# A fused state-space block on eight cores: the decays of a step ahead of b and c's weights, and squares folded on GpSimd

## The chip, the cores and the metric

The kernel runs as one program on the 8 cores of one Trainium2 chip. Every core works alone on its own half of one of four sequences; nothing is exchanged. The metric is the device time of the slowest core, in microseconds. The engines are called PE (TensorE), DVE (VectorE), ACT (ScalarE), POOL (GpSimd) and SP (SyncE, which issues the DMAs). The kernel is written with explicit semaphores: each engine has a list of instructions in program order, and each waits for counts of the others.

## The reference

The input is x, 4 sequences of 512 positions of 512 numbers. Cut to what is computed:

```python
x = x + layernorm(ssm(layernorm(x)))
x = x + layernorm(ffn(layernorm(x)))

def ssm(u):                                  # 128 heads of 64, 8 groups, state of 128
    proj = u @ in_proj_w.T                   # gate 8192 | x, B, C 8192 + 1024 + 1024 | dt 128
    xBC = silu(conv4(xBC) + conv_b)          # causal, 4 taps for each channel
    y = scan(x, dt, A, B, C) + D * x         # y_t = C_t . state_t, state decays by exp(dt * A)
    g = y * silu(gate)
    gg = g.reshape(b, l, 8, 1024)            # 8 groups of 1024 channels
    var = mean(gg * gg, axis=-1)
    g = gg * rsqrt(var + eps) * norm_w
    return g @ out_w.T

def ffn(x):                                  # base linear + top 2 of 8 LoRA experts of rank 16
    ...
```

The scan is computed by chunks: scores C.B times the decays exp(-(cum_i - cum_j)), and a carried state.

## The kernel before, in words

**Tiles.** A core holds 512 positions, of which it puts out the last 256 (BODY, two tiles of 128 positions, BC = 2); the first 256 are there for the state. Channels stand on the 128 partitions. The 8192 channels are 64 tiles of 128 (two heads each), taken two at a time: a *duo* d, 32 in all (ND = 32), four of them to a group (DPG = 4), eight groups.

**Steps.** After a head (normalisation of x, time steps, cumulated decays, first products) there is a loop `for k in STEPS` on every engine, written out by hand for each. In step k, PE does for duo k the turn of the convolved x (`turn`, L525, transposes), the carried state (`carry`, L536 and L542), the product within the chunk (`within`, L553) and with the carried state (`across`, L566); for duo k + 1 the projections of x (`project`, L482, 2 x 12 matmuls of 512 columns) and of the gate; for duo k - 1 the output product (`output`, L581). In steps with k % 4 = 1 it adds b and c of the next group, in steps with k % 4 = 2 the next group's scores and the turn of B, and in steps with k % 4 = 0, last of all, the transposes of the group's squares (`sum_squares`, L642). A turned tile, a projection or such a set of transposes is written to one of four PSUM banks in turn (`add_item`), and the next user of the bank waits until it is read.

**Weights.** Each weight tile comes by DMA into one of five slots of `raw`. ACT copies it to Wc as the high half (`hi_c`, L933), POOL makes the low half, raw minus high (`lo_c`, L1655), and both halves are multiplied. The weights of the output go the same way to Wo, with the low half on DVE (`lo_o`, L1203). A weight tile w stands in slot w % 5 of Wc, in the order of `w_of`.

**ACT** in step k: first tap of x 2k + 2 (`first_tap`, L877), high half of x's weights, first tap of x 2k + 3, `copy_prev` (L926), high half and square of g of duo k - 1 (L985, L1005), `lag` (L912), high half of Wo (L952), `silu_x` (L884), `silu_gate` (L903), high half of the gate's weights, and `decay` of duo k + 1 (L918, an exp over S with a table load ahead of it). DVE multiplies these decays with the scores (`scores`, L1259), does the three other taps of each convolution (`convolve`, L1231), and the state (`advance`, L1247 and L1252).

**The squares.** For each duo, ACT squares g (128 x 512: two channel tiles j by two tiles of positions c), POOL adds the four duos of a group into `ssq` (`sum_squares`, L1706), PE transposes `ssq`, and DVE sums along the row (`mean_squares`, L1326), which gives the sum over the channels of each position. POOL takes the root (`root`, L1675 and L1677), and DVE scales the group's output (`accumulate`, L1338). The last group (7) is done in another way.

What the place of the two parts looks like on ACT, at the end of step k and in PE's list:

```python
                    if is_duo(k + 2):
                        hi_c(w_of("g", k + 2))
                    if bc_of(k + 1) is not None:          # k % 4 == 0
                        hi_c(w_of("b", bc_of(k + 1)))
                    ...
                    decay(k + 1)
```

Of the kernel before, what the change touches and what calls it, by code (L numbers as in the profile page):

```python
# [8 lines left out]
ALU = mybir.AluOpType  # L9
ACT = mybir.ActivationFunctionType  # L10
AX = mybir.AxisListType
# [4 lines left out]
P = 128  # L16
BATCH, SEQ, HID = 4, 512, 512
HALVES = NCORES // BATCH
BODY = SEQ // HALVES
# [9 lines left out]
BC = BODY // P  # L29
# [4 lines left out]
DPG = XC // 2  # L34
# [17 lines left out]
def layer(nc, a, dr, out):  # L52

    with ExitStack() as ctx:
        def sb(name, shape, dt=F32):
            return ctx.enter_context(nc.sbuf_tensor(name, shape, dt))
# [45 lines left out]
        ssq = sb("ssq", [P, 2 * BODY])  # L102
        wdt = ssq[:, :].rearrange("p (k h) -> p k h", k=KT)
        ss = sb("ss", [P, BC])
        rv = sb("rv", [P, BC])

        ident = sb("ident", [P, P])
# [47 lines left out]
        def sems(n, name):  # L155
# [4 lines left out]
        x_in, f_out = sems(CH, "x_in"), sems(BC, "f_out")  # L160

        (par_in, wdt_in, bias_in, a_in, flag_in, base_in, ffn_in, cum_out, ec_out, consts, item, tapped, tap, conved,
         hs_ok, b_ok, c_ok, gated, xs_ok, xw_ok, prev0_ok, decayed, state_ok, lagged,
         last_xw, last_faded, last_ecg, last_yg, last_g, last_hi, last_lo, exped, s_ok, intra, inter, inter_ok, y_ok, summed,
         g_ok, g_hi, g_lo, squared, ss_sum, ss_ok, r_step, r_ok, o_mm, acc_ok, gm_ok, bt_ok, wc_hi, wc_lo, wo_hi, wo_lo) = (
            sem(n) for n in (
                "par_in wdt_in bias_in a_in flag_in base_in ffn_in cum_out ec_out consts item tapped tap conved "
                "hs_ok b_ok c_ok gated xs_ok xw_ok prev0_ok decayed state_ok lagged "
                "last_xw last_faded last_ecg last_yg last_g last_hi last_lo exped s_ok intra inter inter_ok y_ok "
                "summed g_ok g_hi g_lo squared ss_sum ss_ok r_step r_ok o_mm acc_ok gm_ok bt_ok wc_hi wc_lo "  # L170
                "wo_hi wo_lo").split())
# [17 lines left out]
        def is_duo(d):  # L189
            return 0 <= d < ND  # L190


        def bc_of(k):
            g = k // DPG + 1
            return g if k % DPG == 1 and g < GROUPS else None
# [6 lines left out]
        def done_by(k):  # L202
            return k // DPG - 1 if k % DPG == 0 and k > 0 else None


        item_at, bank_of, behind, conv_at, latest = {}, {}, {}, {}, {}
# [48 lines left out]
        def w_of(kind, q):  # L255
            if kind in "bc":
                return 0 if q == 0 else w_of("g", DPG * (q - 1) + 2) + 1
            d = q // 2 if kind == "x" else q
            before = sum(1 for k in range(d - 1) if bc_of(k) is not None)
            return 1 + 2 * d + (kind == "g") + before  # L260
# [54 lines left out]
        def sums_before(d):  # L315
            return (DPG - 1) * (d // DPG) + max(d % DPG - 1, 0)
# [26 lines left out]
        with nc.Block() as block:  # L343
# [92 lines left out]
            def _(pe):  # L436
# [199 lines left out]
                        mm.then_inc(o_mm, 1)  # L636

                def sum_squares(g):
                    pe.wait_ge(ss_sum, (DPG - 1) * (g + 1))
                    bank_free(("q", g))  # L640
                    for t in range(2 * BC):
                        mm = pe.transpose(bank_of["q", g][:, t * P:(t + 1) * P], ssq[:, t * P:(t + 1) * P], ident[:, :])  # L642
                    mm.then_inc(item, 1)

                def sum_squares_last(part):
# [220 lines left out]
            def _(act):  # L866
# [49 lines left out]
                def decay(d):  # L916
                    act.wait_ge(lagged, d + 1)
                    act.activation(S[:, d % NS_BUF, :, :, :, :].rearrange("p h j c i -> p (h j c i)"),  # L918
                                   S[:, d % NS_BUF, :, :, :, :].rearrange("p h j c i -> p (h j c i)"), ACT.Exp, scale=-1.0
                                   ).then_inc(exped, 1)  # L920
# [7 lines left out]
                def hi_c(w):  # L928
                    n = raw_at["t", w]
                    act.wait_ge(raw_in[n % NRAW], 16 * (n // NRAW + 1))  # L930
                    if w >= NW:
                        act.wait_ge(item, item_at[w_user[w - NW]] + 1)
                    act.activation(Wc[:, w % NW, 0, :, :, :].rearrange("p t k c -> p (t k c)"),  # L933
                                   raw[:, n % NRAW, :, :].rearrange("p t c -> p (t c)"), ACT.Copy).then_inc(wc_hi, 1)
# [138 lines left out]
                def hi_base(part):  # L1073
                    act.wait_ge(base_in, 16)
                    act.wait_ge(item, item_at[w_user[NWT - NW + part]] + 1)
                    act.activation(base_part(part, 0), base_raw(part), ACT.Copy).then_inc(base_hi, 1)
# [52 lines left out]
                for k in range(1, ND - 2):  # L1129
                    first_tap("x", 2 * k + 2)  # L1130
                    if k == 1:
                        decay(1)
                    if is_duo(k + 2) and k > 1:
                        hi_c(w_of("x", 2 * k + 4))
                    if k == ND - 3:
                        hi_base(0)
                    first_tap("x", 2 * k + 3)
                    copy_prev(k)
                    hi(k - 1)
                    square(k - 1)  # L1140
                    if k == 1:
                        hi_c(w_of("b", 1))
                        hi_c(w_of("x", 6))
                    if score_of(k) is not None:
                        silu_b(score_of(k))
                        silu_c(score_of(k))
                    lag(k + 1)
                    hi_o(k)
                    silu_x(k + 1)
                    silu_gate(k + 1)  # L1150
                    if is_duo(k + 2):
                        hi_c(w_of("g", k + 2))
                    if bc_of(k + 1) is not None:
                        hi_c(w_of("b", bc_of(k + 1)))
                    if bc_of(k) is not None:
                        first_tap("b", bc_of(k))
                        first_tap("c", bc_of(k))
                    if score_of(k) is not None:
                        copy_bt(score_of(k))
                    decay(k + 1)  # L1160

                k = ND - 2
# [12 lines left out]
                k = ND - 1  # L1175
# [23 lines left out]
            def _(dve):  # L1199
# [121 lines left out]
                def mean_squares(g):  # L1321
                    dve.wait_ge(item, item_at["q", g] + 1)
                    if g > 0:
                        dve.wait_ge(r_ok, g)
                    if g < GROUPS - 1:
                        dve.tensor_reduce(ss[:, :], bank_of["q", g][:, :].rearrange("p (j c n) -> p c j n", j=2, c=BC),  # L1326
                                          AX.XY, ALU.add).then_inc(ss_ok, 1)
                    else:
                        dve.tensor_scalar(ss[:, :], bank_of["q", g][:, 0:BC * P:P], EPS, None, ALU.add).then_inc(ss_ok, 1)

# [217 lines left out]
                for k in range(ND - 2):  # L1548
                    g = done_by(k - 1)
# [44 lines left out]
                k = ND - 2  # L1594
# [10 lines left out]
                k = ND - 1  # L1605
# [45 lines left out]
            def _(pool):  # L1651
# [48 lines left out]
                def sum_squares(d):  # L1700
                    if d % DPG == 0:
                        return
                    pool.wait_ge(squared, d + 1)
                    if sums_before(d) > 0:
                        pool.wait_ge(ss_sum, sums_before(d))
                    pool.tensor_tensor(ssq[:, :], ssq[:, :], sq[:, :] if d < ND - 2 else sq_before, ALU.add  # L1706
                                       ).then_inc(ss_sum, 1)

                def root_x(n):
                    pool.wait_ge(i_var, n + 1)  # L1710
                    pool.tensor_tensor(i_rs[:, n:n + 1], i_mv[:, n, 1:2], eps_t[:, 0:1], ALU.add).then_inc(i_step, 1)
                    pool.wait_ge(i_step, n + 1)
                    pool.tensor_tensor(i_rs[:, n:n + 1], i_rs[:, n:n + 1], mhalf[:, 0:1], ALU.pow).then_inc(i_rstd, 1)
# [28 lines left out]
                for k in STEPS:  # L1742
                    if is_duo(k) and k < ND - 1:
                        if k == 0:
                            pool.wait_ge(fall_ok, 1)
                        weigh_x(k)
                    if is_duo(k - 1) and k < ND:
                        gate(k - 1)
                    if k == ND - 1:
                        gate_decay()  # L1750
                    g = done_by(k - 1)
                    if g is not None:
                        root(g)
                    if k == 1:
                        lo(0)
                    if bc_of(k) is not None:
                        lo_c(w_of("b", bc_of(k)))
                    if is_duo(k + 2) and k > 0:
                        lo_c(w_of("x", 2 * k + 4))
                    if is_duo(k - 1) and k < ND:  # L1760
                        if k > 1:
                            lo(k - 1)
                        if k < ND - 2:
                            sum_squares(k - 1)
                        else:
                            sum_squares(k - 1)
                    if is_duo(k + 2):
                        lo_c(w_of("g", k + 2))
# [62 lines left out]
```

## Time and profile before

| what | value |
|---|---|
| median of 3 runs | 584.54 us (584.47 to 584.90) |
| the profiled execution, its own time | 588.49 us |
| its span (slowest core, 3) | 586.8 us |
| spans of cores 0 to 3 | 586.1 to 586.8 us, granted clock 0.981 to 0.984 |
| spans of cores 4 to 7 | 581.2 to 582.1 us, granted clock 0.996 to 0.997 |
| PE busy | 576.1 us (98%), 3614 matmuls |
| ACT busy | 481.1 us (82%) |
| DVE busy | 444.4 us (76%) |
| POOL busy | 380.4 us (65%) |
| DMA | 84.70 MB, mean 144 GB/s |

The span is the time from the first to the last instruction on a core; the execution's own time is 1.7 us longer. Times in the rows are from the span's start. A row of the timeline merges neighbouring instructions of one line: its start, the time to the end of the last, and in brackets the idle time of the engine before it and who ended it. Matmuls overlap, so the distance between two starts says what one costs, its own length does not.

### The profile page before, as it was taken

What the parts mean: (1) busy time and instruction counts of PE and PEld (TensorE: products, weight loads), DVE (VectorE), ACT (ScalarE), POOL (GpSimd) and SP (SyncE); (2) the same over time, 40 slices, a digit from 0 to 9 for tenths busy, and PEclk for the clock granted to TensorE, in tenths of its full rate; (3) what the DMA queues carried; (4) which work ended last, traced back from release to release, by engine and by line L of the source; (5) the groups of instructions that cost most, each with busy time, mean ns of one, the idle gap of its engine ahead of it and who ended that gap; (6) DMA issues with size and microseconds to landing.
All of it is one profiled execution on the core that took longest, in us unless ns stands there. A gap on an engine that the chain in (4) does not pass through costs nothing.

```text
span 586.8 us, 10289 instructions; the slowest of 8 cores (581.2 to 586.8 us)
## 1 busy us (share of the span) xinstructions
PE 576.1 (98%) x3614; PEld 497.7 (85%) x3614; DVE 444.4 (76%) x696; ACT 481.1 (82%) x790; POOL 380.4 (65%) x265
## 2 busy tenths in 40 slices
PE   8999999999999999999999999999999999999995
PEld 7888788888888888888888888888888888888883
DVE  6978757788666967679676977779676896678987
ACT  4799798896889878896998968897888968999842
POOL 3336657787577657786577866776577965776712
PEclk9989999999999999999999999999999999999999
DMA  8795725564376644655565964557345754670000
GB/s 191 230 239 156 199 91 172 159 159 143 124 157 140 182 116 130 158 159 165 108 170 165 248 154 111 161 162 158 113 168 145 161 152 146 158 159 28 1 1 36
DMA packets 27730, 84.70 MB, mean 144 GB/s; under 512 B 3616, under 2 KB 4640, under 8 KB 27552
## 3 DMA queue, kind: packets, MB, share of 16 engines
q1 hardware_dynamic: 27680, 84.06, 54.1%
q8 instruction: 29, 0.48, 0.3%
q14 instruction: 21, 0.17, 0.1%
HBM read 83.26 MB, written 0.79 MB: 143 GB/s over the span
## 4 chain that ended last, share of the span: by engine, by line
PE 92%; DVE 3%; ACT 2%; issue 1%; POOL 1%; DMA 0%; POOLq 0%; DVEq 0%; ACTq 0%
PE pA L482 50%; PE pO L581 14%; PE pY L553 5%; PE pA L525 5%; PE pA L536 5%; PE pI L566 5%; PE pA L542 2%; PE pO L482 1%; PE pA L667 1%; PE pA L642 1%; DMA xin<-in_x 0%; PE pY L754 0%; PE pA L506 0%; PE pO L600 0%; PE pA L674 0%
## 5 line engine op out<-in xcount | busy, mean ns | idle before, releaser
L482 PE MATMUL pA<-xT,Wc 128*128 128x256 f32 (+2 forms) x1692 | 323.6, 344 | 0.7 <-DVE conv_b L1231 0.7
L482 PEld LDWEIGHTS pA<-xT,Wc 128*128 128x128 f32 x1692 | 265.2, 190 | 40.0 <-issue 5.1
L1655 POOL TENSOR_TENSOR Wc<-raw,Wc 128x1024 fp32r<-128x1024 f32 x70 | 167.6, 2400 | 143.4 <-ACT Wc L933 132.5
L1231 DVE SCALAR_TENSOR_TENSOR conv<-pA,par,conv 128x511 f32<-128x511 f32 x186 | 137.9, 747 | 12.2 <-ACT conv L877 7.6
L1203 DVE SCALAR_TENSOR_TENSOR Wo<-raw,par,Wo 128x512 fp32r<-128x512 f32 x64 | 62.0, 1006 | 60.4 <-ACT Wo L952 60.4
L877 ACT ACTIVATE conv<-pA,par 128x512 f32<-128x512 f32 x62 | 48.2, 777 | 55.0 <-PE pA L482 54.8
L581 PE MATMUL pO<-Wo,gT 128*128 128x512 f32 x360 | 91.8, 403 | 0.0
L912 ACT ACTIVATE S<-S,neg 128x128 f32<-128x128 f32 x256 | 78.4, 392 | 0.0
L581 PEld LDWEIGHTS pO<-Wo,gT 128*128 128x128 f32 x360 | 65.9, 190 | 13.6
L1259 DVE TENSOR_TENSOR S<-S,Gm 128x1024 f32<-128x1024 f32 x32 | 48.3, 1509 | 34.9 <-ACT S L918 34.8
L933 ACT ACTIVATE Wc<-raw 128x1024 fp32r<-128x1024 f32 x71 | 73.9, 1051 | 0.3 <-DMA raw<-in_wc 0.3
L1685 POOL TENSOR_TENSOR y<-y,sgate 128x512 f32<-128x512 f32 x31 | 50.4, 1627 | 4.4
L1268 DVE TENSOR_TENSOR xs<-pA,scale 128x512 f32<-128x512 f32 x64 | 41.2, 685 | 12.6 <-PE pA L525 12.2
L1682 POOL TENSOR_TENSOR y<-y,yi 128x512 f32<-128x512 f32 x31 | 47.4, 1530 | 2.2 <-DVE yi L1279 2.2
L1697 POOL TENSOR_TENSOR gT<-y,gT 128x512 fp32r<-128x512 f32 x31 | 42.8, 1380 | 8.8 <-ACT gT L985 8.8
L952 ACT ACTIVATE Wo<-raw,par 128x512 fp32r<-128x512 f32 x62 | 41.2, 713 | 0.0
L1665 POOL TENSOR_TENSOR xw<-xs,fall 128x256 f32<-128x256 f32 x31 | 29.2, 943 | 17.4 <-DVE xs L1268 17.4
L918 ACT ACT_TABLE_LOAD x31 | 39.8, 1283 | 0.6
L525 PE MATMUL pA<-ident,hsT 128*128 128x128 f32 x256 | 35.5, 282 | 0.0
L553 PE MATMUL pY<-S,xs 128*64 128x128 f32 x512 | 35.2, 280 | 0.0
L918 ACT ACTIVATE S<-S 128x1024 f32<-128x1024 f32 x32 | 34.0, 1063 | 0.3
L525 PEld LDWEIGHTS pA<-ident,hsT 128*128 128x128 f32 x256 | 29.8, 144 | 5.1 <-ACT hsT L884 2.9
(195 smaller groups left out, 714.5 us busy)
## 6 DMA issues: line engine op xcount, KB each, us to landing
raw<-in_wc SPq DMA_DIRECT2D x71, 512.0 KB, 4.9
raw<-in_wo SPq DMA_DIRECT2D x32, 512.0 KB, 5.7
S<-scratch_cum SPq DMA_DIRECT2D x32, 512.0 KB, 6.8
ecb<-scratch_ec SPq DMA_DIRECT2D x64, 128.0 KB, 5.7
xin<-in_x SPq DMA_DIRECT2D x4, 256.0 KB, 4.0
base<-in_base SPq DMA_DIRECT2D x1, 1024.0 KB, 8.2
raw<-in_wc SPq DMA_DIRECT2D x2, 256.0 KB, 8.1
out<-acc SPq DMA_DIRECT2D x2, 256.0 KB, 2.0
```

The costliest lines, as they stand in the source:

```text
L482: mm = pe.matmul(dst, Wc[:, w % NW, wl, part, k, :], xT[:, xl, k, first:end], start=(m == 0), stop=(m == 3 * KT - 1))
L525: mm = pe.transpose(bank_of["t", q][:, c * P:(c + 1) * P], hsT[:, q // 2 % 2, q % 2, c * P:(c + 1) * P], ident[:, :])
L553: mm = pe.matmul(pY[h * HD:(h + 1) * HD, (j * BC + c) * P:(j * BC + c + 1) * P], xs[:, d % 2, PC + c, j * P + h * HD:j * P + (h + 1) * HD] ...
L581: mm = pe.matmul(pO[c][:, :], gT[:, d % 2, gl, (j * BC + c) * P:(j * BC + c + 1) * P], Wo[:, d % NO, j, wl, :], start=(p == 0 and m == 0), ...
L912: ins = act.activation(S[:, d % NS_BUF, h, j, c, :], S[:, d % NS_BUF, h, j, c, :], ACT.Relu, bias=neg[:, 4 * d + 2 * j + h, c:c + 1])
L918: act.activation(S[:, d % NS_BUF, :, :, :, :].rearrange("p h j c i -> p (h j c i)"), S[:, d % NS_BUF, :, :, :, :].rearrange("p h j c i -> ...
L933: act.activation(Wc[:, w % NW, 0, :, :, :].rearrange("p t k c -> p (t k c)"), raw[:, n % NRAW, :, :].rearrange("p t c -> p (t c)"), ACT.Co ...
L1203: dve.scalar_tensor_tensor(out=Wo[:, d % NO, j, 1, :], in0=raw[:, raw_at["o", d] % NRAW, j, :], scalar=norm_of(q), in1=Wo[:, d % NO, j, 0, ...
L1231: ins = dve.scalar_tensor_tensor(out=dst[:, skip:], in0=bank_of[kind, q][:, halo + skip - s:halo + width - s], scalar=tap_of(kind, q, TAPS ...
L1259: dve.tensor_tensor(part, part, Gm[:, g % 2, :, :].rearrange("p c i -> p (c i)").unsqueeze(1).broadcast_to([P, 4, BODY]), ALU.mult).then_i ...
L1655: pool.tensor_tensor(Wc[:, w % NW, 1, :, :, :].rearrange("p t k c -> p (t k c)"), raw[:, n % NRAW, :, :].rearrange("p t c -> p (t c)"), Wc ...
L1685: pool.tensor_tensor(y[:, d % 2, :], y[:, d % 2, :], sgate[:, d % 2, :], ALU.mult).then_inc(g_ok, 1)
```

## The change

On ACT, the high half of b and c's weights of groups 2 to 7 leaves the end of step k - 1 (with k % 4 = 1), where it stood ahead of `decay(k)`, and is made in step k, between the first tap of x 2k + 2 and the high half of x's weights. On POOL, a new `fold` adds the two channel tiles of `ssq` once in a group, behind the group's last `sum_squares`; PE then transposes two tiles of 128 x 128 instead of four and waits for `folded`, and DVE reduces 256 columns instead of 512.

```diff
                 def sum_squares(g):
-                    pe.wait_ge(ss_sum, (DPG - 1) * (g + 1))
+                    pe.wait_ge(folded, g + 1)
                     bank_free(("q", g))
-                    for t in range(2 * BC):
-                        mm = pe.transpose(bank_of["q", g][:, t * P:(t + 1) * P], ssq[:, t * P:(t + 1) * P], ident[:, :])
+                    for c in range(BC):
+                        mm = pe.transpose(bank_of["q", g][:, c * P:(c + 1) * P], ssq[:, c * P:(c + 1) * P], ident[:, :])
                     mm.then_inc(item, 1)
...
                     if k == 1:
                         decay(1)
+                    if bc_of(k) is not None and k > 1:
+                        hi_c(w_of("b", bc_of(k)))
                     if is_duo(k + 2) and k > 1:
                         hi_c(w_of("x", 2 * k + 4))
...
                     if is_duo(k + 2):
                         hi_c(w_of("g", k + 2))
-                    if bc_of(k + 1) is not None:
-                        hi_c(w_of("b", bc_of(k + 1)))
                     if bc_of(k) is not None:
                         first_tap("b", bc_of(k))
...
-                        dve.tensor_reduce(ss[:, :], bank_of["q", g][:, :].rearrange("p (j c n) -> p c j n", j=2, c=BC),
-                                          AX.XY, ALU.add).then_inc(ss_ok, 1)
+                        dve.tensor_reduce(ss[:, :], bank_of["q", g][:, 0:BODY].rearrange("p (c n) -> p c n", c=BC),
+                                          AX.X, ALU.add).then_inc(ss_ok, 1)
...
+                def fold(g):
+
+                    pool.wait_ge(ss_sum, (DPG - 1) * (g + 1))
+                    pool.tensor_tensor(ssq[:, 0:BODY], ssq[:, 0:BODY], ssq[:, BODY:2 * BODY], ALU.add).then_inc(folded, 1)
+
...
                         if k < ND - 2:
                             sum_squares(k - 1)
+                            if done_by(k) is not None:
+                                fold(done_by(k))
```

The order on ACT from the end of a step with k % 4 = 0 into the next one, from `silu_gate` on, before:

```order
L903 ACTIVATE sgate<-pA 128x512
L933 ACTIVATE Wc<-raw 128x1024 x2
L918 ACT_TABLE_LOAD
L918 ACTIVATE S<-S 128x1024
L877 ACTIVATE conv<-pA,par 128x512
L933 ACTIVATE Wc<-raw 128x1024
L877 ACTIVATE conv<-pA,par 128x512
L926 ACTIVATE prev<-pA 128x256
```

and with the change:

```order
L903 ACTIVATE sgate<-pA 128x512
L933 ACTIVATE Wc<-raw 128x1024
L918 ACT_TABLE_LOAD
L918 ACTIVATE S<-S 128x1024
L877 ACTIVATE conv<-pA,par 128x512
L933 ACTIVATE Wc<-raw 128x1024 x2
L877 ACTIVATE conv<-pA,par 128x512
L926 ACTIVATE prev<-pA 128x256
```

One of the two copies to Wc has moved from ahead of the exp of S to behind the first tap of x.

The order on POOL in a step with k % 4 = 0 and at the start of the next one, with the change (line 1712 is the fold; before, the row with it is missing and the others are the same):

```order
L1697 TENSOR_TENSOR gT<-y,gT 128x512
L1706 TENSOR_TENSOR ssq<-ssq,sq 128x512
L1712 TENSOR_TENSOR ssq<-ssq 128x256
L1655 TENSOR_TENSOR Wc<-raw,Wc 128x1024
L1665 TENSOR_TENSOR xw<-xs,fall 128x256
```

The fold stands between the last addition of the group and the low half of the gate's weights.

The order on PE at the end of such a step, with the change (before, L642 stands there with x4):

```order
L566 MATMUL pI<-CT,prev 128x128 x4
L581 MATMUL pO<-Wo,gT 128x512 x12
L642 MATMUL pA<-ident,ssq 128x128 x2
L525 MATMUL pA<-ident,hsT 128x128 x8
L482 MATMUL pA<-xT,Wc 128x512 x24
```

Two of the four transposes ahead of the next step's turns are gone.

## Rows read from the trace of the kernel before

**Rows 1.** The page: the span, and each engine's busy time, its share and instructions

```profile
span 586.8 us, 10289 instructions; the slowest of 8 cores (581.2 to 586.8 us)
PE 576.1 (98%) x3614; PEld 497.7 (85%) x3614; DVE 444.4 (76%) x696; ACT 481.1 (82%) x790; POOL 380.4 (65%) x265
```

**Rows 2.** Busy time by stretch, core 3: length, PE, PEld, DVE, ACT, POOL, clock, DMA

```profile
75.00:550.00 475.00, 475.00 (x3016) 412.06 (x3014) 357.39 (x522) 408.51 (x670) 331.61 (x211) 0.99 0.56 146
```

**Rows 3.** Line 642, PE: ns min/median/max, first and last start; core 3, then core 5

```profile
L642 PE MATMUL pA<-ident,ssq x28: 270/272/273, 114.6 to 521.7; 128*128 128x128 f32 x28
...
L642 PE MATMUL pA<-ident,ssq x28: 270/272/273, 113.6 to 516.9; 128*128 128x128 f32 x28
```

**Rows 4.** Timeline of PE, core 3, end of step 12, step 13, start of 14

```profile
182.45 0.60 PE L642 MATMUL pA<-ident,ssq 128*128 128x128 f32 x4
182.88 1.04 PE L525 MATMUL pA<-ident,hsT 128*128 128x128 f32 x8
183.68 5.76 PE L482 MATMUL pA<-xT,Wc 128*128 128x512 f32 x24
...
194.61 1.05 PE L566 MATMUL pI<-CT,prev 128*128 128x128 f32 x8
...
203.53 6.17 PE L482 MATMUL pA<-xT,Wc 128*128 128x512 f32 x24
```

**Rows 5.** Timeline of POOL, core 3, steps 12 and 13

```profile
178.64 1.27 POOL L1706 TENSOR_TENSOR ssq<-ssq,sq 128x512 f32<-128x512 f32 x1
183.80 2.40 POOL L1655 TENSOR_TENSOR Wc<-raw,Wc 128x1024 fp32r<-128x1024 f32 x1 [3.88 <-ACT Wc L933]
...
188.19 2.08 POOL L1685 TENSOR_TENSOR y<-y,sgate 128x512 f32<-128x512 f32 x1
...
191.18 4.75 POOL L1655 TENSOR_TENSOR Wc<-raw,Wc 128x1024 fp32r<-128x1024 f32 x2
```

**Rows 6.** Lengths of three operations, core 3: ns min/median/max, first and last start

```profile
L1665 POOL TENSOR_TENSOR xw<-xs,fall x31: 618/627/1675, 38.3 to 541.0; 128x256 f32<-128x256 f32 x31
...
L1203 DVE SCALAR_TENSOR_TENSOR Wo<-raw,par,Wo x64: 735/755/1787, 48.3 to 561.1; 128x512 fp32r<-128x512 f32 x64
...
L1685 POOL TENSOR_TENSOR y<-y,sgate x31: 1269/1280/2107, 51.7 to 552.3; 128x512 f32<-128x512 f32 x31
```

**Rows 7.** Timeline of ACT, core 3, end of step 12 and start of step 13

```profile
182.19 0.58 ACT L903 ACTIVATE sgate<-pA 128x512 f32<-128x512 f32 x1
182.67 2.00 ACT L933 ACTIVATE Wc<-raw 128x1024 fp32r<-128x1024 f32 x2
...
185.98 1.06 ACT L918 ACTIVATE S<-S 128x1024 f32<-128x1024 f32 x1
186.95 0.77 ACT L877 ACTIVATE conv<-pA,par 128x512 f32<-128x512 f32 x1
...
189.47 0.78 ACT L877 ACTIVATE conv<-pA,par 128x512 f32<-128x512 f32 x1 [0.81 <-PE pA L482]
190.76 0.39 ACT L926 ACTIVATE prev<-pA 128x256 f32<-128x256 f32 x1 [0.51 <-PE pA L542]
```

**Rows 8.** Timeline of DVE, core 3, step 13

```profile
187.07 2.05 DVE L1259 TENSOR_TENSOR S<-S,Gm 128x1024 f32<-128x1024 f32 x1 [1.67 <-ACT S L918]
...
193.94 0.42 DVE L1252 TENSOR_TENSOR prev<-pA,prev 128x256 f32<-128x256 f32 x1
195.19 2.99 DVE L1203 SCALAR_TENSOR_TENSOR Wo<-raw,par,Wo 128x512 fp32r<-128x512 f32 x2 [0.83 <-ACT Wo L952]
...
200.81 2.31 DVE L1231 SCALAR_TENSOR_TENSOR conv_b<-pA,par,conv_b 128x511 f32<-128x511 f32 x3
```

**Rows 9.** Busy time by stretch: core 3 (PE alone), then core 5 (all engines); the clock follows

```profile
202.00:206.00 4.00, 4.00 (x21) 0.81 0.78 209
...
202.00:206.00 4.00, 4.00 (x19) 3.25 (x18) 3.93 (x7) 1.38 (x2) 3.06 (x3) 1.00 0.86 219
```

More of the change, by code:

```diff
@@ L162, in layer @@
         (par_in, wdt_in, bias_in, a_in, flag_in, base_in, ffn_in, cum_out, ec_out, consts, item, tapped, tap, conved,
-         hs_ok, b_ok, c_ok, gated, xs_ok, xw_ok, prev0_ok, decayed, state_ok, lagged,
+         hs_ok, b_ok, c_ok, gated, xs_ok, xw_ok, prev0_ok, decayed, state_ok, lagged, folded,
          last_xw, last_faded, last_ecg, last_yg, last_g, last_hi, last_lo, exped, s_ok, intra, inter, inter_ok, y_ok, summed,
@@ L167, in layer @@
                 "par_in wdt_in bias_in a_in flag_in base_in ffn_in cum_out ec_out consts item tapped tap conved "
-                "hs_ok b_ok c_ok gated xs_ok xw_ok prev0_ok decayed state_ok lagged "
+                "hs_ok b_ok c_ok gated xs_ok xw_ok prev0_ok decayed state_ok lagged folded "
                 "last_xw last_faded last_ecg last_yg last_g last_hi last_lo exped s_ok intra inter inter_ok y_ok "
```

## The prediction

> **What bounds the kernel now.** I read the page first, for who is busy; then the busy time of every engine over the middle of the run; then the timelines of PE, POOL, ACT and DVE over one pair of steps, because the changed code runs once in four steps. The page has PE busy in 98% of the span [rows 1]. In the stretch from 75 to 550 us PE is busy for 475.00 of 475.00 us, the next engine, ACT, for 408.51 [rows 2]. So in the middle nothing that PE waits for sets the time; PE's own list of instructions does. Any engine's work is free there as long as it ends before PE comes to need it, and any instruction taken off PE's list is won in full. Both edits lie within this stretch: the first fold is in step 4, with its transposes at 114.6 us, the last in step 28, at 521.7 us [rows 3]. The head and the tail, where PE does have gaps, keep their instructions.
>
> The pair of steps I use is 12 (k % 4 = 0, its last PE work the transposes at 182.45) and 13 (k % 4 = 1, from 182.88). The other groups repeat it.
>
> **The change part by part.**
>
> *PE loses two of four transposes, seven times.* The profile shows 28 of them [rows 3]; 14 go. What one costs the engine is the distance between starts, not its own length: the four start at 182.45 and the first turn of the next step at 182.88 [rows 4], which is 0.43 us for four, 0.108 us each. The eight turns behind them, 182.88 to 183.68, give 0.10 us each. 14 x 0.108 = **1.5 us** less on PE, and by the turns' 0.10 it would be 1.4. The row also gives each transpose a length of 272 ns [rows 3], as successive ones overlap; by that length the 14 would be worth 3.8 us. I take the distances, since PE has no gap around them that the overlap could hide in.
> The Trainium skill, TensorE: Matmul & The Clock Gate, Part 4 (PE-mode transpose), puts a 128x128 transpose at about 275 ns in a kernel's context; by that figure the estimate would be 14 x 0.275 = 3.9 us. The length in the row agrees with it, the distance between starts does not.
>
> *GpSimd gets a fold, seven times.* It is a 128x256 addition right behind the 128x512 one, which starts at 178.64 and takes 1.27 us, thus ends at 179.91 [rows 5]. The nearest row in shape is the 128x256 product into xw: 0.62 us at least, 0.63 in the median, 1.68 at most, where it met another engine's work [rows 6]. I take 0.63, half of the 1.27 of the double width, so the fold ends near 180.6, at worst at 181.7. PE asks for it at 182.45: **1.9 us of cover**, at worst 0.8. Behind the fold POOL's queue has the low half of the gate weights, and that one waits for ACT in any case: POOL sits idle 3.88 us before 183.80 [rows 5]. So nothing on POOL's queue moves. DVE may be held up by a fold that falls on its low halves of Wo in step 12; what it does next for PE is the scaling of the turned x, which waits for PE itself. DVE's reduction reads half as many columns; it is shorter and off the path. Cost: 0.
>
> *ACT makes the high half of b's and c's weights later, six times.* Before, two copies stand together at 182.67, 2.00 us for both, then the table load, and the exp at 185.98 to 187.04 [rows 7]. Without the second copy the exp ends about 0.95 us sooner, near 186.1. The copy now stands behind the first tap of x 28. That tap runs at 186.95 [rows 7], as soon as the exp is over. Its product is complete half of 5.6 us before the next one (24 matmuls in 5.76 us by their lengths, a little less by starts [rows 4]), and the next one's tap starts at 189.47, after 0.81 us of idling for PE. So the first tap could start near 186.7. Tap 0.77 and two copies 2.00 later it is 189.47: the second tap is on time, with **no margin** by lengths, and some 0.2 us by starts, which overlap. If it is late, copy_prev has another 0.51 us of idle before it [rows 7]. Cost: 0.
> The moved copy's product, the high half, is what POOL needs at 191.18 [rows 5]; it is there by 188.5, 2.7 us ahead. POOL's low half of b, and with it the b product on PE behind the work of 194.61, keep their times. The slot of raw is freed by that low half, so SP's queue loads as before.
>
> *What the earlier exp buys.* DVE's scores begin at 187.07 on the exp, DVE then works without a pause to the end of the state at 193.94 + 0.42 = 194.36, and PE's across starts at 194.61 [rows 4, 8]: only 0.25 us of cover. It is no wait today, so there is nothing to win; but since PE now comes 0.22 us earlier (two transposes), the fold alone would have left 0.03. With the exp 0.95 us sooner the cover is about 1 us. The other cover that shrinks is at the turns: silu_gate ends at 182.77 [rows 7], and the second turned tile, which needs its bank, starts four transposes behind 182.88, at 183.3; 0.5 us becomes 0.3. Still no wait.
>
> **Sum.** -1.5 (PE) + 0 + 0 = -1.5 us against the profiled execution's own 588.49 us (span 586.8 and 1.7 around it), thus 587.0. The median of the runs shown, 584.54, is 3.95 us below that execution; I take the same 1.5 us off it: **583.0 us**. A measurement can tell this kernel from no change at about 0.2%, here 1.17 us; the forecast is 0.26%, just past it.
>
> **Rivals.**
>
> *The gain is eaten by a DVE chain that gets longer.* In step 14 PE's x product starts at 203.53 into the bank that conv_b leaves at 200.81 + 2.31 = 203.12 [rows 4, 8]: 0.41 us of cover. The two low halves of Wo ahead in that chain take 2.99 us, though their median is 0.755 and their maximum 1.787 [rows 6, 8], so they already collide with POOL. If the shifted order makes both take the maximum, they take 3.57, the product waits 0.17 us, six times: 1.0 us back, 584.0. For it: the cover is thin, and the scores move against POOL's gate (2.08 us at 188.19, where it mostly takes 1.28 [rows 5, 6]). Against it: this chain starts at the copy into Wo on ACT (0.83 us of idle before 195.19), which is paced by PE. Chance 0.15.
>
> *A lower granted clock in more places (slower).* Between 202 and 206 us core 3 was granted 0.81, core 5 1.00 [rows 9]. From the first transposes to the last, core 3 needs 407.1 us, core 5 403.3 [rows 3]: 3.8 us over six groups, 0.63 per group. The timed runs lie below the profiled one, so they may hold fewer such stretches. If packing PE's list tighter brings one more per group, seven cost 4.4 us: 587.4; it decides from three on (1.9 against 1.5). Against it: PE is without a gap already, and 14 short transposes are 0.3% of its list. Chance 0.06.
> The Trainium skill, TensorE: Matmul & The Clock Gate, Part 1 (Seeing it yourself), says that once three cores of a die run dense matmuls a current limiter holds the die at 13/16 while the load lasts. The value agrees, the holding does not: over the middle core 3 averages 0.99 [rows 2].
>
> *Transposes are worth their full length.* 14 x 0.272 = 3.8 us, 580.7. It needs gaps in PE's list that no row shows. Chance 0.04.
>
> **How the numbers follow.** The forecast has 0.75. Its own spread is the 0.4 us of the runs shown and some 0.3 us for clock stretches that fall otherwise: 582.3 to 583.7. The range reaches up over the eaten gain to 584.7, beyond no change: 582.3 to 584.7. Faster by over 0.2% (below 583.37) holds most of the forecast and the third rival, 0.65; the rest of the forecast and the eaten gain are within 0.2%, 0.28; slower 0.07.
>
> **What would show it.** Right: 14 transposes on L642 with distances of 0.11 us and no wait in front; a fold of 0.6 to 0.7 us at least 1.5 us ahead of PE; PE still at full busy time from 75 to 550 us; steps with k % 4 = 0 shorter by 0.22 us, all others unchanged; the second tap of step 13 with almost no idle before it; the state's end 1 us ahead of PE's across. Wrong: a fold over 2.5 us; an idle PE before across, before the x product of steps 6, 10, 14 and so on, or before L642; groups on die 1 that take more than 67.0 us with a clock of 0.81 in them.

## The result, and the profile after

The change is a little slower, not faster: 585.44 us against 584.53 us (medians of 22 runs each), ratio 1.0015, 95% interval 1.0008 to 1.0021. The forecast was 583.0, its range 582.3 to 584.7. In some executions of most kernels the cores of one die, or of both, were granted less of the clock than the others and the time rose, up to 663 us; the medians count these executions, the ratios leave them out. In the profiled execution every core was granted 0.997 to 0.999 of the clock, while that of the kernel before had 0.981 to 0.984 on cores 0 to 3; so the two spans (583.8 now, 586.8 before) do not compare the kernels. I compare cores at full clock: core 0 after, core 5 before.

From the page after, then the same line on the chain from the page before, and the busy time from 75 to 550 us on core 0 after and on core 5 before (columns as in [rows 1, 2]):

```profile
span 583.8 us, 10268 instructions; the slowest of 8 cores (582.6 to 583.8 us)
PE 569.7 (98%) x3600; PEld 490.4 (84%) x3600; DVE 443.7 (76%) x696; ACT 480.7 (82%) x790; POOL 389.3 (67%) x272
PE 77%; DVE 9%; ACT 7%; issue 3%; DMA 2%; SPq 1%; POOL 0%; DVEq 0%; POOLq 0%; ACTq 0%
```

```profile
PE 92%; DVE 3%; ACT 2%; issue 1%; POOL 1%; DMA 0%; POOLq 0%; DVEq 0%; ACTq 0%
```

```profile
75.00:550.00 475.00, 474.17 (x3021) 410.11 (x3019) 359.99 (x527) 410.97 (x678) 343.30 (x220) 1.00 0.59 146
...
75.00:550.00 475.00, 474.94 (x3043) 411.49 (x3042) 360.11 (x527) 411.39 (x679) 335.01 (x213) 1.00 0.56 146
```

PE has 14 matmuls fewer, but in the middle it is busy for 474.17 of 475.00 us where it was busy for 474.94: gaps have come. The chain that ended last used to be 92% PE; now PE has 77% of it, and DVE and ACT together 16%.

PE's timeline, core 0 after, around step 13:

```profile
249.49 0.38 PE L642 MATMUL pA<-ident,ssq 128*128 128x128 f32 x2
249.71 1.04 PE L525 MATMUL pA<-ident,hsT 128*128 128x128 f32 x8
...
261.45 1.05 PE L566 MATMUL pI<-CT,prev 128*128 128x128 f32 x8
...
269.33 1.04 PE L525 MATMUL pA<-ident,hsT 128*128 128x128 f32 x8
270.47 2.77 PE L482 MATMUL pA<-xT,Wc 128*128 128x512 f32 x11
```

and core 5 before, end of step 13:

```profile
267.96 1.04 PE L525 MATMUL pA<-ident,hsT 128*128 128x128 f32 x8
268.75 2.54 PE L482 MATMUL pA<-xT,Wc 128*128 128x512 f32 x10
```

The two transposes take 249.49 to 249.71, 0.22 us, where four took 0.43 [rows 4]. But from the first turn of step 14 to its x product (the first projection of x, which needs the PSUM bank that conv_b leaves) it is now 1.14 us, and was 0.79. Here the wait sits. It comes six times, on every core.

DVE's timeline, core 0 after:

```profile
253.14 1.22 DVE L1259 TENSOR_TENSOR S<-S,Gm 128x1024 f32<-128x1024 f32 x1 [1.18 <-ACT S L918]
254.36 2.32 DVE L1231 SCALAR_TENSOR_TENSOR conv<-pA,par,conv 128x511 f32<-128x511 f32 x3
...
259.80 0.42 DVE L1252 TENSOR_TENSOR prev<-pA,prev 128x256 f32<-128x256 f32 x1
262.00 3.40 DVE L1203 SCALAR_TENSOR_TENSOR Wo<-raw,par,Wo 128x512 fp32r<-128x512 f32 x2 [1.78 <-ACT Wo L952]
...
268.03 2.30 DVE L1231 SCALAR_TENSOR_TENSOR conv_b<-pA,par,conv_b 128x511 f32<-128x511 f32 x3
```

and POOL's:

```profile
247.02 1.07 POOL L1712 TENSOR_TENSOR ssq<-ssq 128x256 f32<-128x256 f32 x1
250.81 2.41 POOL L1655 TENSOR_TENSOR Wc<-raw,Wc 128x1024 fp32r<-128x1024 f32 x1 [2.73 <-PE pA L525]
253.18 1.67 POOL L1665 TENSOR_TENSOR xw<-xs,fall 128x256 f32<-128x256 f32 x1
254.81 1.30 POOL L1682 TENSOR_TENSOR y<-y,yi 128x512 f32<-128x512 f32 x1
256.25 1.28 POOL L1685 TENSOR_TENSOR y<-y,sgate 128x512 f32<-128x512 f32 x1
...
258.42 4.72 POOL L1655 TENSOR_TENSOR Wc<-raw,Wc 128x1024 fp32r<-128x1024 f32 x2
```

Read these from the first turn of step 13 (249.71 here, 182.88 in [rows 4]). POOL's pair of low halves starts at 8.71 us and ends at 13.4; before it started at 8.30 [rows 5]: **0.4 us later**. DVE's low halves of Wo start at 12.3 in both, but take 3.40 us instead of 2.99 [rows 8]: they run beside the end of POOL's pair for 1.1 us, before for 0.7. conv_b ends at 268.03 + 2.30 = 270.33, that is 20.6 instead of 20.2, and PE's x product follows 0.14 us behind, at 270.47.

Why POOL is late shows at 253: the scores now start at 253.14, an instant ahead of xw at 253.18, and xw takes 1.67 us where it mostly took 0.63 [rows 6]. In return the gate no longer meets the scores (1.28, before 2.08 [rows 5]). That is 1.04 us lost for 0.80 won. The rest, 0.2 us, is PE being 0.22 us earlier, while the first low half (250.81) waits for ACT's copy, which is not paced by PE there. (Its row names PE's turns, whose semaphore came last by the profile; the copy that it waits for ran from 249.69 to 250.73, in ACT's rows below.)
The Trainium skill, SBUF — State Buffer, SBUF: two separate sides, says that VectorE and GpSimd share one port pair: where the VectorE operation has two inputs in SBUF and the GpSimd one reads SBUF, the one that starts first holds the pair for its whole instruction and the other is blocked. The trace agrees: the scores start 0.04 us ahead of xw, and xw ends 0.49 us behind their end at 254.36. The taps of a convolution, of whose two tensors one (pA) is in PSUM, take 2.32 us for three, and POOL's two products beside them (254.81 and 256.25) keep their 1.30 and 1.28 us.

The kernel before already showed this meeting one step earlier, where only one copy stands ahead of the exp. DVE, then POOL, core 5 before, step 12:

```profile
168.97 1.23 DVE L1259 TENSOR_TENSOR S<-S,Gm 128x1024 f32<-128x1024 f32 x1 [1.72 <-ACT S L918]
```

```profile
169.00 1.68 POOL L1665 TENSOR_TENSOR xw<-xs,fall 128x256 f32<-128x256 f32 x1
...
172.07 1.27 POOL L1685 TENSOR_TENSOR y<-y,sgate 128x512 f32<-128x512 f32 x1
```

xw takes 1.68 us and the gate 1.27 there, against 0.62 and 2.08 in step 13: the move gives step 13 the pattern of step 12, and the 0.25 us between the two could be read off beforehand.

### The profile page after: what moved, and what is told of

Its sections match the earlier page's. It is cut to its first block, busy times and chain, and to the rows that moved or that the text cites. A ratio compares the mean times of both kernels' runs of the same rounds, so it can differ in the third digit from the quotient of the medians.

```text
span 583.8 us, 10268 instructions; the slowest of 8 cores (582.6 to 583.8 us)
## 1 busy us (share of the span) xinstructions
PE 569.7 (98%) x3600; PEld 490.4 (84%) x3600; DVE 443.7 (76%) x696; ACT 480.7 (82%) x790; POOL 389.3 (67%) x272
## 4 chain that ended last, share of the span: by engine, by line
PE 77%; DVE 9%; ACT 7%; issue 3%; DMA 2%; SPq 1%; POOL 0%; DVEq 0%; POOLq 0%; ACTq 0%
PE pA L482 43%; PE pO L581 11%; PE pA L536 4%; PE pY L553 4%; PE pI L566 4%; PE pA L525 4%; DVE conv_b L1231 3%; ACT S L912 2%; PE pA L542 2%; DVE Wo L1203 2%; DMA raw<-in_wc 2%; DVE acc L1338 1%; PE pO L482 1%; ACT Wo L952 1%; DVE y L1318 1%
## 5 line engine op out<-in xcount | busy, mean ns | idle before, releaser
L482 PE MATMUL pA<-xT,Wc 128*128 128x256 f32 (+2 forms) x1692 | 319.6, 341 | 1.9 <-DVE conv_b L1231 1.8
L482 PEld LDWEIGHTS pA<-xT,Wc 128*128 128x128 f32 x1692 | 261.4, 188 | 42.2 <-issue 7.4
L1203 DVE SCALAR_TENSOR_TENSOR Wo<-raw,par,Wo 128x512 fp32r<-128x512 f32 x64 | 68.5, 1107 | 65.9 <-ACT Wo L952 65.9
L1259 DVE TENSOR_TENSOR S<-S,Gm 128x1024 f32<-128x1024 f32 x32 | 43.5, 1358 | 32.3 <-ACT S L918 32.2
L1685 POOL TENSOR_TENSOR y<-y,sgate 128x512 f32<-128x512 f32 x31 | 45.6, 1470 | 4.4
L1665 POOL TENSOR_TENSOR xw<-xs,fall 128x256 f32<-128x256 f32 x31 | 35.6, 1149 | 18.6 <-DVE xs L1268 18.6
L525 PE MATMUL pA<-ident,hsT 128*128 128x128 f32 x256 | 34.1, 274 | 0.0
L884 ACT ACTIVATE hsT<-conv 128x1024 f32<-128x1024 f32 x32 | 33.8, 1058 | 0.3
```

Of the source, the lines that this page charges most:

```text
L482: mm = pe.matmul(dst, Wc[:, w % NW, wl, part, k, :], xT[:, xl, k, first:end], start=(m == 0), stop=(m == 3 * KT - 1))
L525: mm = pe.transpose(bank_of["t", q][:, c * P:(c + 1) * P], hsT[:, q // 2 % 2, q % 2, c * P:(c + 1) * P], ident[:, :])
L1203: dve.scalar_tensor_tensor(out=Wo[:, d % NO, j, 1, :], in0=raw[:, raw_at["o", d] % NRAW, j, :], scalar=norm_of(q), in1=Wo[:, d % NO, j, 0, ...
```

## The experiments

Every ratio compares kernels on one chip. The first eight runs were made on one whose cores were granted 0.81 for 4 to 15 us around the first turns of steps 6, 10 .. 26, in some groups or in all; their ratios are known to 0.3 to 0.5% and decide little. The last four were made on a chip that granted 0.996 to 0.999 in their profiled executions. I therefore read one more quantity from PE's timeline: the time from the first turn of step 4m to that of step 4m + 4 (m = 1 to 6), median over all groups of all cores in which the granted clock was 1.0 throughout, and the time from the first turn of step 4m + 2 to its x product. Six such groups make the middle of the kernel, so a difference of 0.1 us is 0.6 us of the time.

| kernel | groups | a group, us | turn to x, us | ratio to before, 95% interval |
|---|---|---|---|---|
| before | 24 | 67.17 | 0.79 | |
| the change | 48 | 67.33 | 1.19 | 1.0015 (1.0008 to 1.0021) |
| the change again | 12 | 67.32 | 1.15 | 0.9997 (0.9966 to 1.0028) |
| fold alone | 16 | 67.10 | 0.82 | 0.9934 (0.9901 to 0.9966) |
| fold alone, again | 16 | 67.05 | 0.82 | 0.9984 (0.9939 to 1.0029) |
| move alone | 8 | 67.33 | 0.98 | 1.0021 (0.9990 to 1.0052) |
| both, b's convolve ahead | 14 | 67.18 | 0.79 | 0.9971 (0.9938 to 1.0004) |
| the same, again | 8 | 67.20 | 0.79 | 0.9970 (0.9921 to 1.0019) |
| fold, b's convolve ahead | 20 | 67.06 | 0.79 | 0.9976 (0.9935 to 1.0017) |
| before, b's convolve ahead | 16 | 67.17 | 0.79 | 0.9965 (0.9925 to 1.0005) |
| both, b's and c's ahead | 48 | 66.95 | 0.79 | 0.9969 (0.9957 to 0.9981) |
| both, root later | 48 | 66.95 | 0.79 | 0.9977 (0.9968 to 0.9986) |
| both, all three | 48 | 66.92 | 0.79 | 0.9972 (0.9961 to 0.9983) |
| before, POOL late | 48 | 67.45 | 1.09 | 1.0027 (1.0015 to 1.0039) |

For the change itself: 6 x 0.16 = 0.96 us more, less the 0.22 us of the seventh fold, whose step has no such successor: 0.7 us, against 0.9 measured.

**1. The fold without the move.**

```diff
                     if bc_of(k) is not None and k > 1:
-                        hi_c(w_of("b", bc_of(k)))
...
+                    if bc_of(k + 1) is not None:
+                        hi_c(w_of("b", bc_of(k + 1)))
```

> The fold without ACT's move. Theory A (phase of POOL against DVE): PE gains 0.22 us in each of 7 steps (1.5 us). In steps with k % 4 = 1, POOL and the exp come 0.2 us later as seen from PE's first turn, so DVE's low halves of Wo and conv_b end 0.2 us later (20.4 us behind that turn, before 20.2), and PE's x product in steps 6, 10 .. 26 waits about 0.15 us; across waits about 0.1 us besides. 6 x 0.25 us go back: 584.5 us, same as before. Rival B (the move of ACT alone makes the wait): no wait in steps 6, 10 .. 26, 583.0 us.

A group takes 67.10, 0.07 to 0.12 us under the kernel before: the fold alone gains, though only a third to a half of its 0.22. PE does wait 0.1 us at across, as expected, and the x product waits 0.03 us instead of 0.15: as across comes 0.1 us late, PE needs conv_b later too. So theory A had the 0.2 us shift right and counted one delay twice. The time does not settle it: the ratio of 0.9934 is far more than the groups give, and came out as 0.9984 when the same kernel was run again (run 8). PE's timeline, core 0, step 5:

```profile
125.20 1.68 PE L482 MATMUL pA<-xT,Wc 128*128 128x256 f32 x12
126.77 1.16 PE L566 MATMUL pI<-CT,prev 128*128 128x128 f32 x8
```

Across starts 1.57 us behind the gate product instead of the 1.52 seen after the change (259.93 to 261.45), and its eight pieces take 1.16 us instead of 1.05.

**2. The move without the fold**: the hunk of ACT alone, on the kernel before.

> ACT's move without the fold (four transposes stay). Theory A: the scores start 0.95 us sooner, just ahead of POOL's xw, which then takes 1.68 us instead of 0.63; POOL's two low halves of weights end 0.25 us later, conv_b too, and PE's x product waits 0.15 to 0.2 us, six times: 585.6 us, slower by 1.1 us, no gain anywhere. Rival C (the fold alone makes the wait): xw stays at 0.63 us, 584.5 us, same.

A group takes 67.33, 0.16 us more than before, with a wait of 0.98 - 0.79 = 0.19 us for the x product. POOL, core 0, in a group at full clock (first turn at 389.96):

```profile
393.25 1.67 POOL L1665 TENSOR_TENSOR xw<-xs,fall 128x256 f32<-128x256 f32 x1
...
396.33 1.27 POOL L1685 TENSOR_TENSOR y<-y,sgate 128x512 f32<-128x512 f32 x1
```

xw meets the scores and the gate does not, with no fold in the kernel: rival C falls. By the timed runs alone (1.0021, with 1 inside the interval) this would be open.

The two parts add up. In the groups at full clock conv_b ends 20.19 us behind the first turn of step 4m + 1 in the kernel before, 20.40 with the fold alone, 20.44 with the move alone and 20.67 with both (medians).

**3. Both parts, with b's convolve ahead of fade on DVE.**

```diff
-                    fade(k)
...
                     if bc_of(k) is not None:
                         convolve("b", bc_of(k))
+                    fade(k)
```

> Both parts of the change, with DVE's convolve of b put ahead of fade in steps with k % 4 = 1, so that the bank which the x product waits for is read about 0.6 us sooner. Theory A: the wait of 0.4 us in steps 6, 10 .. 26 is gone and the 1.5 us of the transposes show: 583.0 us. If the wait had another cause than conv_b (the turns themselves, the weights), it stays, and the time is that of the change, 585.4 us.

The wait ahead of the first x product is gone (0.79), and still a group takes 67.18, not 66.95. The group's four steps show it in the third. DVE and PE, core 0, step 6:

```profile
137.92 1.51 DVE L1231 SCALAR_TENSOR_TENSOR conv_c<-pA,par,conv_c 128x256 f32<-128x256 f32 x3
```

```profile
136.55 6.03 PE L482 MATMUL pA<-xT,Wc 128*128 128x512 f32 x24
142.42 1.03 PE L536 MATMUL pA<-xs,Bt 128*128 128x256 f32 x4
```

The two x products take 5.87 us by starts (136.55 to 142.42), and 5.60 where nothing waits (250.50 to 256.10, step 13 after the change). The second one needs the bank that conv_c leaves at 137.92 + 1.51 = 139.43, and starts 0.15 us behind it. The wait had moved on by one bank: my expectation was half right. What runs 9 and 10 then test is that the cause is not conv_b's place but that all of DVE's list behind the low halves of Wo is late.

**4. The kernel before with the same order on DVE**, as a control.

> The kernel before, with DVE's convolve of b put ahead of fade. Control for the run with both parts: by theory A nothing waits for conv_b before the change, so 584.5 us, same, within 0.3 us. If this order is worth something of its own, it shows here.

67.17, exactly the kernel before. The timed ratio (0.9965, interval up to 1.0005) is inconclusive.

**5 to 8. On the same chip**: the change, both with b's convolve ahead, that order with the fold but without the move, and the fold alone.

> The change as it is, beside the others of this call. Theory A: where the granted clock is 1.0 all along, the wait of 0.4 us in steps 6, 10 .. 26 is there and the time is 0.9 us over the kernel before (585.4 against 584.5). Where a core is granted 0.81 around the turns of these steps, the turns last 0.16 us longer and hide part of that wait, so that the core comes out nearer to the kernel before, or up to 1.0 us under it.

> Both parts and the convolve of b ahead of fade. Theory A: 1.5 us under the kernel before, with no wait in steps 6, 10 .. 26; 2.4 us under the change where the clock is 1.0. If a rival is right by which the wait belongs to the turns or the weights, it is level with the change.

> The fold and the convolve of b ahead of fade, with ACT's copy of b left where it was. Theory A: the x product waits no more, but across keeps its 0.1 us in steps 5, 9 .. 25 (the exp comes late), so 1.5 - 0.6 = 0.9 us under the kernel before, and 0.6 us above the version with both parts. If the move is worth nothing even then, the two are level.

> The fold alone. Theory A: at clock 1.0 PE waits 0.15 us for conv_b and 0.1 us at across in each of six groups, 1.5 us in all against 1.5 us saved: level with the kernel before. If the conv_b wait is hidden by a lower clock, up to 0.9 us under it.

The groups at full clock repeat the earlier ones (67.32, 67.20, 67.05). The ratio of the change (0.9997, 0.9966 to 1.0028) tells it neither from no change nor from 1.0015. The traces do show that the lower clock covers part of the wait, as on core 3 in [rows 4, 9]: in the 24 groups of run 5 with a stretch of 4 to 5 us at 0.81, the x product comes 1.13 us behind the turn, and 0.96 in the 24 such groups of run 4, where nothing waits. That is a wait of 0.17 us instead of 0.40. Run 6 missed its expectation of 1.5 us as run 3 had. Run 7 falls the other way round than expected: without the move a group takes 67.06, with it 67.18 to 67.20. As long as DVE's list stays late, the move costs more than the 0.1 us at across that it saves.

**9. Both parts, with b's and c's convolve ahead.**

```diff
-                    if score_of(k) is not None:
-                        convolve("c", score_of(k))
...
                     if bc_of(k) is not None:
                         convolve("b", bc_of(k))
+                        convolve("c", bc_of(k))
+                    fade(k)
```

> Both parts, with DVE's convolve of b and that of c ahead of fade and of the next step's scaling. Theory A2 (DVE's whole list behind the low halves of Wo comes 0.43 us late, and whichever bank PE needs next shows it): with b alone ahead, the wait went over to the second x product, which needs conv_c's bank. With both ahead no x product waits, a group of four steps at clock 1.0 takes 66.95 us (before 67.17, the change 67.33, b alone ahead 67.19). If the 0.24 us that stayed with b ahead had another cause, the group stays at 67.19.

**10. Both parts, with POOL's root behind the two low halves.**

```diff
-                    if g is not None:
-                        root(g)
...
                     if is_duo(k + 2) and k > 0:
                         lo_c(w_of("x", 2 * k + 4))
+                    if g is not None:
+                        root(g)
```

> Both parts and DVE's list as in the change; only POOL's root (0.9 us) goes behind the two low halves of weights in steps with k % 4 = 1, so that these end at about 12.6 us behind PE's first turn, as before the change (13.0) or sooner, not at 13.45. Theory A (the wait comes from POOL's low halves holding up DVE's): the low halves of Wo end at 15.3 us or sooner instead of 15.7, conv_b at 20.2, no x product waits, a group takes 66.95 us. If POOL's place has nothing to do with it, the group stays at 67.33.

**11. Both remedies at once.**

> Both remedies at once, over the change. Theory A: PE has no wait left in these steps that either remedy has not taken away already, so 66.95 us per group, level with each of them alone, about 1.5 us under the kernel before.

**12. The kernel before, with POOL held up.**

```diff
                     if bc_of(k) is not None:
+                        if k > 1:
+                            pool.tensor_tensor(pad[:, :], ones[:, :], ones[:, :], ALU.mult)
                         lo_c(w_of("b", bc_of(k)))
```

> The kernel before, neither fold nor move; POOL gets one needless product of 128x128 (about 0.35 us) ahead of the low half of b's weights in steps 5, 9 .. 25. Theory A: this shift of POOL alone makes the wait: low halves of Wo and conv_b end 0.3 us later, the x product waits, the group goes from 67.17 to about 67.4 us. If the wait needs the new order on ACT or the fold, the group stays at 67.17.

Both remedies give the forecast group, 66.95, on their own, and together no more that counts (66.92): 582.53, 582.83 and 582.70 us against 584.17, 1.3 to 1.6 us faster in the medians, and all three intervals lie below 1. The two take the wait away from opposite ends. Run 9 leaves POOL late and lets PE's banks go first. Run 10 does not touch DVE's order: core 0, first turn at 247.91; POOL, then DVE, then PE:

```profile
255.68 4.75 POOL L1655 TENSOR_TENSOR Wc<-raw,Wc 128x1024 fp32r<-128x1024 f32 x2
```

```profile
260.21 1.44 DVE L1203 SCALAR_TENSOR_TENSOR Wo<-raw,par,Wo 128x512 fp32r<-128x512 f32 x2 [1.79 <-ACT Wo L952]
```

```profile
267.53 1.04 PE L525 MATMUL pA<-ident,hsT 128*128 128x128 f32 x8
268.32 5.76 PE L482 MATMUL pA<-xT,Wc 128*128 128x512 f32 x24
```

POOL's pair ends at 12.5 us behind the turn, just as DVE's starts (12.3), and DVE's takes 1.44 us instead of 3.40. The root's two instructions, now behind the pair, are held up instead (0.64 and 1.09 us, where they took 0.20 and 0.70), and conv_b ends at 19.7 us, 0.7 us ahead of PE. The wait is gone.

Run 12 makes the wait without either part of the change. POOL, DVE and PE, core 0, first turn at 248.60 (lines are one higher here):

```profile
256.85 0.40 POOL L1759 TENSOR_TENSOR pad<-ones 128x128 f32<-128x128 f32 x1
257.21 4.75 POOL L1656 TENSOR_TENSOR Wc<-raw,Wc 128x1024 fp32r<-128x1024 f32 x2
```

```profile
260.89 3.33 DVE L1204 SCALAR_TENSOR_TENSOR Wo<-raw,par,Wo 128x512 fp32r<-128x512 f32 x2 [0.83 <-ACT Wo L953]
...
266.84 2.30 DVE L1232 SCALAR_TENSOR_TENSOR conv_b<-pA,par,conv_b 128x511 f32<-128x511 f32 x3
```

```profile
268.21 1.04 PE L526 MATMUL pA<-ident,hsT 128*128 128x128 f32 x8
269.29 5.07 PE L483 MATMUL pA<-xT,Wc 128*128 128x512 f32 x21
```

0.36 us more on POOL, which was busy for only 65% of the span [rows 1], make DVE's low halves 0.3 us longer (3.33, before 2.99 [rows 8]), and PE's x product starts 1.08 us behind the turn instead of 0.79. Six times 0.28 is 1.7 us, and the median is 585.89 against 584.17.

## Why the prediction was wrong

The time came out above the stated range, and the kernel slower, which had a chance of 0.07. The step that failed is the cost of 0 for the move: the forecast took GpSimd's and VectorE's work in step 13 to keep its length. The prediction's own sign of being wrong, an idle PE before the x product of steps 6, 10, 14 and so on, is what the traces show.

- **PE's 1.5 us**: right. 14 transposes left, 0.22 us in each of seven steps; the steps with k % 4 = 0 went from 15.85 to 15.63 us (medians at full clock). With the wait removed they show in the time: 1.3 to 1.6 us in runs 9 to 11.
- **The fold**: its length was mis-sized, 1.07 us in all seven places (247.02 above) instead of 0.63. It runs beside DVE's low halves of Wo, which take 2.28 us where they took 1.78 to 1.80 in step 12 of the kernel before. DVE, core 0 after:

```profile
246.36 2.28 DVE L1203 SCALAR_TENSOR_TENSOR Wo<-raw,par,Wo 128x512 fp32r<-128x512 f32 x2 [1.78 <-ACT Wo L952]
...
250.35 1.29 DVE L1268 TENSOR_TENSOR xs<-pA,scale 128x512 f32<-128x512 f32 x2 [0.33 <-PE pA L525]
```

  The fold ends at 248.09, 1.4 us ahead of PE; the cover of 1.9 us was 0.5 too generous, and enough. DVE too still waits for PE, by 0.33 us, before it scales the turned x. Cost 0: right.
- **The late copy on ACT**: the second tap comes without a pause, as read from the rows. ACT after:

```profile
249.69 1.04 ACT L933 ACTIVATE Wc<-raw 128x1024 fp32r<-128x1024 f32 x1
...
253.55 0.78 ACT L877 ACTIVATE conv<-pA,par 128x512 f32<-128x512 f32 x1 [0.44 <-PE pA L482]
254.23 2.00 ACT L933 ACTIVATE Wc<-raw 128x1024 fp32r<-128x1024 f32 x2
256.31 0.78 ACT L877 ACTIVATE conv<-pA,par 128x512 f32<-128x512 f32 x1
```

- **The earlier exp**: the state ends at 260.22, 1.2 us ahead of across at 261.45: right. The prediction left the fold alone 0.03 us of cover there; it ran short by 0.1 us (run 1).
- **"Cost: 0" for the move, and "POOL's low half of b ... keep their times"**: here it failed. I followed each engine's dependences and found them all covered, but did not ask whom the scores meet once the exp comes 0.95 us sooner on ACT's list. They start 3.43 us behind PE's first turn instead of 4.19 and meet xw, and POOL's list comes out 0.25 us later (run 2). The fold's "nothing on POOL's queue moves" missed as well, seen from PE: PE is 0.22 us earlier and ACT's copy, which POOL waits for, is not (0.92 us behind the turn before, 1.10 after, by the start of POOL's low half), which adds 0.2 (run 1). Together VectorE's low halves of Wo take 3.40 us instead of 2.99, and conv_b ends 0.4 to 0.5 us late.
- **The rival with the longer DVE chain** is what happened: its place, its bank and its six repetitions are those of the trace. Its reasons were half right: the scores do shift against POOL, but onto xw, and the start of the chain does keep its time (12.3 us behind the turn), as the reason against it said, while its length does not. Its price was mis-sized twice. The cover of 0.41 us was read on core 3, whose turns were stretched by a granted clock of 0.81. At full clock it is 0.2 us (268.53 to 268.75 on core 5 before, DVE's row below), and 0.14 of that goes to handing over from DVE to PE (270.33 to 270.47 after the change). So 0.06 us was left, and a chain 0.4 to 0.5 us longer makes a wait of 0.35 to 0.47, 0.40 in the median, instead of 0.17: 2.4 us given back instead of 1.0. Less the 1.5 us saved that is the measured 0.9 us; with that price the rival would have been the slower case.

```profile
266.23 2.30 DVE L1231 SCALAR_TENSOR_TENSOR conv_b<-pA,par,conv_b 128x511 f32<-128x511 f32 x3
```

- **"nothing that PE waits for sets the time", in the middle**: true from 75 us on. But the one idle stretch of PE that its timeline names between 60 and 550 us in the kernel before is for this very bank, at the x product of step 2; it pointed at the thinnest cover. PE, core 3 before:

```profile
67.85 1.57 PE L482 MATMUL pA<-xT,Wc 128*128 128x512 f32 x5 [0.74 <-DVE conv_b L1231]
```

- **A lower clock in more places**: not seen in the profiled execution (0.997 to 0.999). **Transposes at their full length**: wrong; the distance decides.

What stays open: counted by the waits the change comes out 0.9 us slower, as measured, counted by the lengths of the groups 0.7; and the timed runs of the two parts alone were too scattered to weigh them in the time; their shares come from the groups.

## What to carry to other kernels

When one engine is full, a list of covers is not enough: take the cover at the clock that the timed runs have, take the hand-over off it, and look for the thinnest one downstream of anything that moves. Where VectorE reads two tensors from SBUF, it and GpSimd held each other up in every case shown here, so a move on a third engine that shifts one against the other can have a price even where every wait seems covered. And when a fix makes one wait vanish without the gain, look at the next bank before giving up the cause.

## What the runs showed of the hardware that I had not expected

Where cores were granted 0.81, it was for stretches of 4 to 15 us at nearly the same places of the program, around the first turns of steps 6, 10 .. 26; in the profiled executions of the last four runs, on another chip, there were none (0.996 to 0.999). Such a stretch can hide a part of a wait: 0.17 us of it were left there in run 5, and 0.40 at full clock. A GpSimd product of 0.40 us, once in four steps and six times in all, for which no semaphore waits, cost 1.7 us.
